# Two layers on one core: routing rows from one product stage, three steps moved between engines, four new instruction orders, constant products at both ends

## The chip, the cores and the metric

The kernel runs on one core of one Trainium2 chip. A core has a matrix engine (TensorE, PE in the profile), a vector engine (VectorE, DVE), an activation engine (ScalarE, ACT), a general engine (GpSimd, POOL) and a queue engine (SyncE, SP) that issues most of the DMAs. Each engine runs its own list of instructions strictly in the order written, and the lists meet at semaphores. The metric is the time of one execution on the device, in microseconds (us).

## The reference, cut to what matters

The input is 8 batches of 128 tokens by 128 features, and 8 contexts of 128 by 96. Two layers follow, each a cross-attention and a feed-forward part, always with a layer norm without gain in front and the input added behind:

```python
x = x + _L0_xattn_ref(_layernorm(x), ctx_768, Wv, bv, Wt, bt)       # cosine of two projections
x = x + _L0_ffn_ref(_layernorm(x), router_w, ..., wq, wk, wv, wo)   # mixture of 4 attention experts
x = x + _L1_xattn_ref(_layernorm(x), ctx_768, Wq, ..., Wo, bo)      # 16-head cross-attention
x = x + _L1_ffn_ref(_layernorm(x), w_gate, w_up, w_down)            # gated FFN, inputs and weights rounded to 4-bit floats
```

In the expert part each token goes to the two experts with the highest router probability. An expert is a 16-head attention over the tokens that chose it, and its output is weighted by the token's probability:

```python
probs = softmax(x @ router_w + router_b); _, top2 = top_k(probs, 2)
for e in range(4):
    member = (top2 == e).any(-1)
    att = softmax(where(member_of_key, q[e] @ k[e].T * 0.5, -1e9))
    out += where(member, probs[:, e], 0) * ((att @ v[e]) @ wo[e])
```

In the last part every 16 neighbouring values of the normed input, and of the hidden row, share a scale (their largest absolute value over 6) and are rounded to a grid.

## The kernel before, in words

Everything stays on the chip between the loads at the start and the eight stores at the end. A batch is one tile of 128 tokens. The work is cut in named steps, each a function of the batch b (or of the front group g) under each engine's block, and each engine's list is a sequence of calls of these steps written out by hand: PE from line 526, POOL from 807, ACT from 1093, DVE from 1436. Nothing but the lists and the semaphore waits at the head of each step sets the order. PSUM's eight banks (four pairs) are given out in PE's list: the number in a call such as `front_sel(0, 5)` is the bank, and `take` (line 154) makes PE wait until the bank's last reader has signalled.

**Front.** Three groups of batches, `FRONTS = ((0,), (1, 2, 3), (4, 5, 6, 7))`. ACT takes mean and square sum of x (`front_stats`), POOL makes the reciprocal deviation by a power and the shift (`front_rstd`), ACT applies them (`front_n1`), PE transposes (`front_n1T`), projects (`front_fv`, and `front_ft` for the context), multiplies (`front_dots`) and sums squares (`front_nrm`); DVE and POOL make the cosine (`front_nsq`, `front_rn`, PE's `front_rt`, `front_cos`), and POOL adds x (`front_x1`). The second norm goes the same way up to the transposed `n2T`. `front_logits` on PE and DVE, an exponential on ACT (`front_probs`) and `front_route` on DVE give each token's rank of each expert, and from it `sel` (12 columns a batch: first choice, second choice, and a large negative number where the expert is not chosen) and the weights `w_sel`. Routing is then turned in two product stages: `front_rows` transposes `sel` to rows (a product, copied by ACT to `sel_rows`), and `front_sel` spreads these rows over 128 partitions by three products with `pick_bf`, copied by ACT to `selT`.

**Experts.** For each batch: projections q, k and v; POOL masks q with `selT` (`moe_qbf`, `moe_qslots`) and makes key masks (`moe_keys`); PE forms the scores of a bf16 copy (`moe_max`), DVE takes the row maxima of each half pair (line 1330) into `comb`, whose other columns hold the choice (`moe_comb`); PE turns `comb` (`moe_mv`); then exact scores with maxima subtracted (`moe_scores`, lines 373 and 377), exponentials on ACT (line 1006), values and sums on PE (387, 399), weights, output and `moe_x2`.

**Cross-attention and FFN.** Per batch in the same manner: norm, q and k with heads masked, maxima on DVE (line 1365), clipped scores (1377), exponentials (1067), values and sums (485, 488), `cross_att`, `cross_out`, `cross_x3`. Then the fourth norm (`tail_stats` on ACT, `tail_rstd` on POOL, the norm itself on DVE in `tail_n4`, line 1142), block scales and rounding shared by DVE and POOL, transposes, gate and up products, tanh, and the same rounding of the hidden row (`tail_hidden*`, `hidden_up`, `hidden_back`), the transpose `tail_hiddenT` (516), the product `tail_down` (523), `tail_result` and a store by SP.

`warm(at, n)` (line 170) issues n products of a constant with itself into a bank that nobody reads. 82 of them stand in the first part of PE's list.

Of the kernel before, what the change touches and what calls it, by code (L numbers as in the profile page):

```python
# [20 lines left out]
def mixed_layers_kernel(  # L21
# [9 lines left out]
    G = 4  # L31
# [13 lines left out]
    with ExitStack() as stack:  # L45
# [3 lines left out]
        def psum(name, shape, dt=F32):  # L49
# [9 lines left out]
        earlier, slot_rank = sb("earlier", [P, E, E]), sb("slot_rank", [P, 2, E])  # L59
# [15 lines left out]
        pick_bf, pick = sb("pick_bf", [R, 3, P], BF16), sb("pick", [R, P])  # L75
# [10 lines left out]
        sel, w_sel = sb("sel", [P, B, R], BF16), sb("w_sel", [P, B, R])  # L86
        sel_rows, w_rows = sb("sel_rows", [R, B, P], BF16), sb("w_rows", [R, B, P])
# [9 lines left out]
        over, ties = sb("over", [P, F, E, E]), sb("ties", [P, F, E, E])  # L97
# [51 lines left out]
        def _(pe):  # L149
# [125 lines left out]
            def front_rows(g, at):  # L275
                pe.wait_ge(s["routed"], g + 1)
                ps = take("rows", g, at, (s["rows_s"], g + 1))
                for k, b in enumerate(FRONTS[g]):
                    last = mm(ps[0:R, k * P:(k + 1) * P], sel[:, b, :], ident_bf[:], start=True, stop=True)
                last.then_inc(s["rows_ps"], 1)  # L280

            def front_wrows(g, at):
                pe.wait_ge(s["routed"], g + 1)
# [30 lines left out]
            def moe_q(b, at):  # L314
                if b == 0:
                    pe.wait_ge(s["wq_s"], 1)
                    pe.wait_ge(s["split_s"], 1)
# [160 lines left out]
            def cross_values(b, at):  # L478
                if b == 0:
                    pe.wait_ge(s["late"], 1)  # L480
# [45 lines left out]
            warm(6, 8); front_cT(0, 6); warm(6, 7); setup_cos(6); front_ft(0, 6); front_n1T(0, 7); warm(6, 1)  # L526
            front_fv(0, 6); warm(6, 3); front_dots(0, 6); front_nrm(0, 7); front_cT(1, 4); setup_bv(5); warm(7, 4)
# [3 lines left out]
            front_wrows(0, 2); cross_kv(0, 4); front_sel(0, 5); front_wsel(0, 2); cross_kv(1, 4); setup_ffn(0, 7)  # L531
            front_cT(2, 5); warm(0, 6); moe_max(0, 0, 0, 1); warm(0, 17); moe_max(0, 1, 0, 1); warm(6, 6)
            front_ft(2, 6); warm(5, 4); front_n2T(1, 5); moe_mv(0, 2); front_logits(1, 6); moe_q(1, 5); moe_k(1, 6)
            front_n1T(2, 5); moe_scores(0, 0, 0, 1); front_rows(1, 6); front_fv(2, 4); moe_q(2, 5); front_dots(2, 4)
            front_sel(1, 6); moe_scores(0, 1, 0, 1); front_nrm(2, 6); moe_values(0, 0, 4); moe_max(1, 0, 0, 1)
            moe_k(2, 6); front_sel(2, 7); moe_values(0, 1, 4); front_wrows(1, 6); moe_max(1, 1, 0, 1)
            front_rt(2, 7); moe_v(1, 6); moe_q(3, 4); front_sel(3, 6); front_wsel(1, 7); moe_v(2, 4); moe_mv(1, 6)
            moe_max(2, 0, 0, 1); moe_sums(0, 7); setup_ffn(1, 6); moe_scores(1, 0, 0, 2); moe_max(2, 1, 1, 3)
            moe_spread(0, 0); setup_ffn(2, 2); front_n2T(2, 3); moe_mv(2, 6); moe_scores(1, 1, 0, 2)
            front_logits(2, 6); moe_values(1, 0, 7); moe_k(3, 6); moe_sums(1, 4); front_rows(2, 6)  # L540
            moe_scores(2, 0, 0, 1); moe_values(1, 1, 6); moe_v(3, 7); moe_max(3, 0, 0, 2); moe_q(4, 2)
            moe_values(2, 0, 6); moe_scores(2, 1, 0, 1); moe_k(4, 7); moe_out(0, 4); moe_spread(1, 7)
            moe_sums(2, 4); moe_max(3, 1, 0, 1); front_sel(4, 6); cross_n3T(0, 7); moe_values(2, 1, 5)
            cross_q(0, 6); moe_out(1, 7); moe_max(4, 0, 0, 1); moe_mv(3, 6); moe_spread(2, 7)
            moe_scores(3, 0, 0, 2); moe_q(5, 6); cross_n3T(1, 7); cross_max(0, 0, 1); cross_q(1, 7)
            front_wrows(2, 6); moe_scores(3, 1, 0, 2); moe_max(4, 1, 1, 3); moe_values(3, 0, 0)
            cross_scores(0, 1, 2); moe_sums(3, 6); moe_mv(4, 7); cross_shifts(0, 0); moe_k(5, 1)
            cross_shifted(0, 0); cross_shifted(0, 1); moe_values(3, 1, 7); moe_out(2, 6); moe_scores(4, 0, 0, 1)
            cross_values(0, 6); cross_max(1, 0, 2); front_wsel(2, 7); front_sel(5, 2); cross_out(0, 6)
            moe_spread(3, 3); moe_v(4, 7); moe_max(5, 0, 0, 2); cross_shifts(1, 2); cross_kv(2, 7); moe_q(6, 2)  # L550
            moe_values(4, 0, 7); moe_scores(4, 1, 0, 1); cross_scores(1, 2, 3); cross_n3T(2, 0); moe_k(6, 1)
            cross_shifted(1, 0); moe_sums(4, 2); moe_max(5, 1, 0, 2); cross_shifted(1, 1); cross_q(2, 3)
            front_sel(6, 0); cross_values(1, 6); moe_mv(5, 7); cross_max(2, 0, 2); moe_out(3, 3)
            moe_values(4, 1, 7); moe_max(6, 0, 0, 2); cross_shifts(2, 2); cross_kv(3, 3); moe_v(5, 7)
            moe_scores(5, 0, 0, 1); cross_n3T(3, 7); front_sel(7, 4); moe_q(7, 5); cross_out(1, 6); moe_v(6, 0)
            cross_scores(2, 1, 3); moe_scores(5, 1, 0, 2); cross_shifted(2, 0); cross_q(3, 0); cross_shifted(2, 1)
# [943 lines left out]
```

## Time and profile before

| | |
|---|---|
| runs | 269.56, 269.86 and 270.29 us, median 269.86 |
| profiled execution | 269.67 us, its span 267.9 us |
| mean granted TensorE clock | 0.962 of full speed |
| busy | PE 228.5, DVE 195.2, ACT 147.5, POOL 142.5 us |
| DMA | 3.91 MB, nearly all in the first 30 us |

The span runs from the first to the last instruction. A step's line number is that of the instruction inside it; copies by ACT all have line 837. A product of two f32 operands shows as two matmuls. In a timeline row the first number is the start, the second the time to the end of the group's last instruction, xN the count of merged instructions, and the bracket tells how long the engine was idle before and what ended that.

### The profile page before, as it was taken

Reading aid. Unit: us, or ns where it says so; the run is one execution under the profiler, and the core shown is the slowest. Engines: PE = TensorE matmul, PEld = TensorE weight load, DVE = VectorE, ACT = ScalarE, POOL = GpSimd, SP = SyncE. Lnnn points to the kernel's source line nnn. Section 1 sums busy time; section 2 is a strip of 40 time slices with the busy share of each in tenths; the row PEclk is TensorE's granted clock in tenths of the full one; section 3 lists DMA queues with packets and bytes.
Section 4 is the critical chain, followed back from the end, with each engine's and each line's share of the span. In section 5 each row is a group of like instructions: output and inputs, shape, how many; then the busy total and the mean of one; then the engine's idle time right before and its main releaser. Section 6 shows DMA issues by size and latency. Waiting matters only on the chain.

```text
span 267.9 us, 7814 instructions
## 1 busy us (share of the span) xinstructions
PE 228.5 (85%) x3003; PEld 161.0 (60%) x3003; DVE 195.2 (73%) x416; ACT 147.5 (55%) x380; POOL 142.5 (53%) x213
## 2 busy tenths in 40 slices
PE   6787988999989998899987989899999988766453
PEld 3444965777766677577675567577576664453322
DVE  8762586408748458765789599888998999969880
ACT  5534378884885565756662873743668256243010
POOL 8365359289833039014819693308458758254521
PEclk9999799999999999999999999999999999979775
DMA  5501200000000000000000000000000000000000
GB/s 145 137 25 51 79 0 4 0 2 0 2 2 4 2 2 1 2 2 2 2 2 4 0 2 2 2 4 4 0 4 2 12 10 2 10 13 0 11 21 10
DMA packets 7891, 3.91 MB, mean 15 GB/s; under 512 B 2230, under 2 KB 7856, under 8 KB 7856
## 3 DMA queue, kind: packets, MB, share of 16 engines
q1 hardware_dynamic: 6272, 2.63, 3.7%
q10 hardware_dynamic: 1584, 0.79, 1.0%
q8 instruction: 25, 0.41, 0.6%
q14 instruction: 10, 0.08, 0.1%
HBM read 2.89 MB, written 0.52 MB: 13 GB/s over the span
## 4 chain that ended last, share of the span: by engine, by line
PE 53%; DVE 20%; issue 10%; POOL 10%; ACT 6%; POOLq 0%; ACTq 0%; DVEq 0%
PE pair L310 6%; PE pair L373 5%; PE pair L174 4%; PE pair L399 3%; PE pair L387 3%; PE pair L485 3%; DVE pair L1377 2%; PE pair L488 2%; DVE shift_f L1365 2%; PE pair L335 2%; PE pair L421 2%; ACT p_sb L1006 2%; PE pair L308 2%; DVE recx L1384 2%; POOL q_slot L730 2%
## 5 line engine op out<-in xcount | busy, mean ns | idle before, releaser
L1330 DVE TENSOR_REDUCE comb<-pair 128x8 bf16<-128x1024 f32 x32 | 37.8, 1224 | 5.8 <-PE pair L350 5.8
L1006 ACT ACTIVATE p_sb<-pair 128x1024 f32<-128x1024 f32 x32 | 31.9, 1021 | 11.7 <-PE pair L377 11.5
L721 POOL TENSOR_TENSOR q_bf<-q_sb,selT 128x512 bf16<-128x512 f32 x16 | 18.6, 1172 | 7.8 <-ACT selT L837 5.7
L1377 DVE TENSOR_SCALAR pair<-pair 128x1024 f32<-128x1024 f32 x16 | 19.2, 1227 | 4.3 <-PE pair L463 4.3
L1365 DVE TENSOR_REDUCE shift_f<-pair 128x8 f32<-128x1024 f32 x16 | 18.9, 1218 | 2.1 <-PE pair L449 2.0
L174 PE MATMUL pair<-ident 128*128 128x256 bf16 x82 | 14.9, 332 | 6.5 <-POOL ident L646 1.6
L373 PE MATMUL pair<-q_slot,k_sb 32*128 32x256 f32 x256 | 18.3, 399 | 1.7 <-POOL keys_bf L740 0.7
L730 POOL TENSOR_TENSOR q_slot<-q_sb,selT 128x512 f32<-128x512 f32 x16 | 18.2, 1157 | 0.6 <-ACT selT L837 0.6
L1067 ACT ACTIVATE px<-pair 128x1024 f32<-128x1024 f32 x16 | 16.1, 1026 | 4.2 <-PE pair L474 3.9
L387 PE MATMUL pair<-p_sb,v_sb 128*32 128x256 f32 x256 | 17.1, 384 | 1.1 <-ACT p_sb L1006 1.1
L399 PE MATMUL pair<-p_sb,den_rows 128*32 128x128 f32 x512 | 15.6, 274 | 0.3 <-ACT p_sb L1006 0.3
L373 PEld LDWEIGHTS pair<-q_slot,k_sb 32*128 32x128 f32 x256 | 11.9, 184 | 6.5 <-issue 5.7
L791 POOL TENSOR_TENSOR h_v<-hidden,h_rec 128x352 f32<-128x352 f32 x8 | 6.3, 792 | 17.5 <-DVE h_rec L1230 17.5
L174 PEld LDWEIGHTS pair<-ident 128*128 128x128 bf16 x82 | 8.4, 114 | 11.6 <-ACT vt L907 2.2
L637 POOL TENSOR_TENSOR ln_rstd<-ln_var,neg_half 128x1 f32<-128x1 f32 (+2 forms) x22 | 14.1, 640 | 1.8
L485 PE MATMUL pair<-px,vx 128*32 128x128 f32 x256 | 14.0, 294 | 1.2 <-ACT px L1067 1.2
L399 PEld LDWEIGHTS pair<-p_sb,den_rows 128*32 128x32 f32 x512 | 13.6, 110 | 2.0 <-issue 0.8
L747 POOL TENSOR_TENSOR x<-x,bo 128x128 f32<-128x128 f32 x8 | 3.7, 459 | 19.6 <-DVE x L1360 19.5
L766 POOL TENSOR_TENSOR qx_heads<-qx,head_mask 128x512 f32<-128x512 f32 x8 | 8.3, 1040 | 10.6 <-PE pair L463 6.7
L488 PE MATMUL pair<-px,sums 128*32 128x128 f32 x256 | 13.7, 287 | 0.0
L842 ACT ACTIVATE junk<-x 128x128 f32<-128x128 f32 x24 | 7.4, 308 | 9.9 <-DVE x L1360 7.9
L1264 DVE TENSOR_SCALAR norm_sq<-pair 128x2 f32<-128x2 f32 (+2 forms) x3 | 0.5, 163 | 16.1 <-PE pair L250 16.1
(260 smaller groups left out, 633.6 us busy)
## 6 DMA issues: line engine op xcount, KB each, us to landing
out_dram<-result SPq DMA_DIRECT2D x8, 64.0 KB, 1.6
wq_load<-in_L_ffn_wq_dram ACTq DMA_DIRECT2D x1, 256.0 KB, 2.9
wk_load<-in_L_ffn_wk_dram ACTq DMA_DIRECT2D x1, 256.0 KB, 4.1
wv_sb<-in_L_ffn_wv_dram ACTq DMA_DIRECT2D x1, 256.0 KB, 4.3
wo_sb<-in_L_ffn_wo_dram SPq DMA_DIRECT2D x16, 16.0 KB
x_sb<-in_x_dram SPq DMA_DIRECT2D x1, 256.0 KB, 4.2
x_sb<-in_x_dram SPq DMA_DIRECT2D x1, 192.0 KB, 3.0
c_sb<-in_ctx_dram SPq DMA_DIRECT2D x1, 192.0 KB, 5.6
```

What stands on the lines that cost most here:

```text
L174: mm(bank[at][:, 0:2 * P], ident[:].bitcast(BF16)[:, 0:P], ident[:].bitcast(BF16), start=True, stop=True)
L373: mm(ps[i // 2][:, i % 2, gi * 2 * P:(gi + 1) * 2 * P], k_sb[rows_of(i), b % 2, 2 * gp + gi, :], q_slot[rows_of(i), b % 2, :, 2 * gp + gi, ...
L387: last = mm(ps[rows_of(i), gi * 2 * P:(gi + 1) * 2 * P], v_sb[:, b % 2, 4 * i + 2 * gp + gi, :], p_sb[:, 2 * gp + i // 2, i % 2, gi, :], s ...
L399: last = mm(ps[rows_of(i), 0:P], den_rows[:, 4 * slot + g].rearrange("p a c -> p (a c)"), p_sb[:, 2 * (g // 2) + i // 2, i % 2, g % 2, slo ...
L485: mm(ps[rows_of(i), 0:P], vx[:, b % 2, i, R * j:R * j + R], px[:, i // 2, i % 2, j, :], start=j == 0, stop=j == G - 1, skip_group_check=True)
L488: last = mm(ps[rows_of(i), P:2 * P], sums[:, j, :], px[:, i // 2, i % 2, j, :], start=False, stop=j == G - 1, skip_group_check=True)
L721: pool.tensor_tensor(q_bf[:, b % 2, slot], q_sb[:, b % 2], selT[:, b, slot, :].unsqueeze(1).to_broadcast([P, G, P]), ALU.mult).then_inc(s[ ...
L730: done = pool.tensor_tensor(q_slot[:, b % 2, slot], q_sb[:, b % 2], selT[:, b, slot, :].unsqueeze(1).to_broadcast([P, G, P]), ALU.mult)
L1006: act.activation(p_sb[:, 2 * gp + r].rearrange("p k a t -> p (k a t)"), pair_row[home["s", b, gp][r]], ACT.Exp).then_inc(s["exp_s"], 1)
L1330: dve.tensor_reduce(comb[:, b % 2, slot, 2 * r:2 * r + 2, :, 0].rearrange("p i g -> p (i g)"), pair[home["mx", b, slot][r]][:].rearrange(" ...
L1365: dve.tensor_reduce(shift_f[:, 8 * r:8 * r + 8], pair[home["xm", b][r]][:].rearrange("p k (j s) -> p (k j) s", j=G), AX.X, ALU.max, negate ...
L1377: dve.tensor_scalar(ps, ps, -CLAMP, CLAMP, ALU.max, ALU.min).then_inc(s["clip_s"], 1)
```

## The change

1. Routing by one product stage. `sel` becomes three blocks of 32 columns, in which DVE writes the choice already repeated (8 columns for each expert). `front_sel` takes its transpose by 12 products of 32 columns, one for each block and each group of 32 partitions. `front_rows`, its copy, `pick_bf` and `slot_rank` go. `front_route` compares the unnormalised exponentials, sums `over` and `ties` in one reduction, and signals `routed`; the normalisation and `w_sel` become a step of their own, `front_weights`, with its own semaphore. The shift by the largest logit becomes the bias of ACT's exponential, one instruction for each batch.
2. The first group's addition of x moves from POOL's `front_x1` to DVE's `front_cos`. POOL keeps groups 1 and 2.
3. The fourth norm's application moves from DVE to ACT (`tail_n4`), with a third POOL step in `rstd` for the shift. `moe_comb` moves from DVE to ACT.
4. POOL's `setup_late` is split in `setup_den`, `setup_spread` and `setup_sums`, each with its semaphore, and stands later in POOL's list.
5. All four lists are reordered, with new banks. PE's list has 56 constant products up to the first experts' work, and 67 between the last batches' steps, where there were none.

SP's list is the same.

```diff
             def front_sel(b, at):
-                pe.wait_ge(s["picks"], 1)
-                pe.wait_ge(s["rows_s"], FRONT_OF[b] + 1)
+                if b == 0:
+                    pe.wait_ge(s["masks"], 1)
+                pe.wait_ge(s["routed"], FRONT_OF[b] + 1)
                 ps = take("sel", b, at, (s["sel_s"], b + 1))
                 for q in range(3):
-                    last = mm(ps[:, q * P:(q + 1) * P], pick_bf[:, q, :], sel_rows[:, b, :], start=True, stop=True)
+                    for i in range(G):
+                        last = mm(ps[rows_of(i), q * P:(q + 1) * P], sel[:, b, q, :], ident_bf[:], start=q == 0, stop=True,
+                                  skip_group_check=True)
                 last.then_inc(s["sel_ps"], 1)
...
-            warm(6, 8); front_cT(0, 6); warm(6, 7); setup_cos(6); front_ft(0, 6); front_n1T(0, 7); warm(6, 1)
...
-            front_ft(1, 7); front_rt(0, 6); warm(6, 10); front_n1T(1, 6); warm(6, 3); front_fv(1, 6); warm(6, 4)
-            front_dots(1, 6); warm(6, 7); front_n2T(0, 6); warm(7, 2); front_nrm(1, 7); front_logits(0, 6)
-            moe_k(0, 4); moe_q(0, 6); front_rt(1, 7); moe_v(0, 4); setup_out_bias(6); front_rows(0, 5)
...
-            front_cT(2, 5); warm(0, 6); moe_max(0, 0, 0, 1); warm(0, 17); moe_max(0, 1, 0, 1); warm(6, 6)
...
+            warm(6, 11); front_cT(0, 6); warm(7, 8); front_n1T(0, 7); setup_cos(4); warm(6, 3); front_ft(0, 6)
+            warm(6, 4); front_fv(0, 6); warm(6, 3); front_dots(0, 6); front_nrm(0, 7); front_cT(1, 4); warm(6, 10)
+            front_ft(1, 6); warm(7, 6); front_rt(0, 7); front_n1T(1, 4); warm(6, 3); front_fv(1, 6); warm(6, 4)
+            front_dots(1, 6); front_n2T(0, 7); setup_bv(4); front_logits(0, 7); front_nrm(1, 5); setup_ffn(0, 6)
+            moe_q(0, 7); front_sel(0, 6); front_rt(1, 4); moe_k(0, 6); front_wrows(0, 7); setup_ffn(1, 5)
+            warm(0, 4); moe_max(0, 0, 0, 1); cross_kv(0, 6); front_wsel(0, 7); moe_v(0, 4); front_cT(2, 5)
+            moe_max(0, 1, 0, 1); front_ft(2, 7); cross_kv(1, 6); setup_out_bias(5); moe_mv(0, 7); front_n2T(1, 5)
...
+            tail_gate(4, 2); cross_shifted(7, 0); tail_hiddenT(3, 7); cross_shifted(7, 1); tail_n4T(5, 0)
+            warm(6, 4); cross_values(7, 6); tail_gate(5, 0); warm(6, 3); cross_out(7, 6); tail_down(3, 7)
...
+            tail_n4T(7, 6); warm(6, 4); tail_down(4, 6); tail_gate(7, 0); tail_hiddenT(5, 7); warm(6, 3)
+            tail_down(5, 6); tail_hiddenT(6, 7); warm(6, 3); tail_down(6, 6); warm(6, 12); tail_hiddenT(7, 6)
+            warm(6, 3); tail_down(7, 6)
...
-                if which < 4:
-                    link(last)
-                    last = pool.tensor_tensor(ln_shift[at], ln_mean[at], ln_rstd[at], ALU.mult)
+                link(last)
+                last = pool.tensor_tensor(ln_shift[at], ln_mean[at], ln_rstd[at], ALU.mult)
...
-            setup(); setup_late(); front_rstd(0); front_sq(0); front_rn(0); front_rstd(1); weights_up(0)
...
+            setup(); front_rstd(0); front_sq(0); front_rstd(1); front_rn(0); weights_up(0); front_rstd2(0)
+            front_sq(1); weights_back(0); front_rn(1); moe_qbf(0, 0); front_x1(1); moe_keys(0); moe_qbf(0, 1)
+            weights_up(1); front_rstd2(1); moe_qslots(0); setup_sums(); setup_spread(); cross_k_heads(0)
+            setup_den(); front_rstd(2); moe_qbf(1, 0); moe_keys(1); moe_qbf(1, 1); moe_qslots(1); weights_back(1)
...
-                act.activation(probs[:, 0:n, :], logits[:, 0:n, :], ACT.Exp).then_inc(s["probs_s"], 1)
+                for k in range(n):
+                    last = act.activation(probs[:, k, :], logits[:, k, :], ACT.Exp, bias=n_max[:, k:k + 1])
+                last.then_inc(s["probs_s"], 1)
...
+            def tail_n4(b):
+                act.wait_ge(s["rstd4"], b + 1)
+                if b >= 1:
+                    act.wait_ge(s["n4q_s"], b)
+                norm_apply(n4[:], x3[:, b, :], 4, b).then_inc(s["n4_s"], 1)
...
+            loads(); front_stats(0); front_n1(0); setup_heads(0); setup_cos(); front_cT(0); setup_heads(1)
+            front_ft(0); front_n1T(0); front_fv(0); front_stats(1); front_stats(2); front_stats(3); front_dots(0)
+            front_cT(1); front_n1(1); front_n1(2); front_n1(3); front_ft(1); front_n1T(1); front_stats2(0)
+            front_fv(1); front_n2(0); front_n2T(0); front_dots(1); front_probs(0); setup_ffn(0); moe_comb(0)
+            front_sel(0); moe_q(0); moe_k(0); front_wrows(0); setup_ffn(1); front_stats2(1); front_stats2(2)
...
+            weights_scales(0); front_cos(0); weights_round(0); front_logits(0); front_nsq(1); front_route(0)
+            setup_bv(); front_weights(0); front_cos(1); weights_scales(1); moe_max(0, 0, 0); setup_bq1()
...
+            tail_hidden_round(5); tail_n4_round(7); tail_hidden(6); tail_hidden_scales(6); tail_hidden_round(6)
+            tail_result(4); tail_hidden(7); tail_hidden_scales(7); tail_result(5); tail_hidden_round(7)
+            tail_result(6); tail_result(7)
```

## Rows read from the trace of the kernel before

**Rows 1.** The page, busy time by engine and the chain that ended last, by engine

```profile
PE 228.5 (85%) x3003; PEld 161.0 (60%) x3003; DVE 195.2 (73%) x416; ACT 147.5 (55%) x380; POOL 142.5 (53%) x213
...
PE 53%; DVE 20%; issue 10%; POOL 10%; ACT 6%; POOLq 0%; ACTq 0%; DVEq 0%
```

**Rows 2.** Four stretches: length, busy us of each engine (instructions), clock, DMA share, GB/s

```profile
0.00:39.60 39.60, 32.49 (x181) 21.68 (x181) 25.50 (x87) 19.29 (x68) 21.30 (x41) 0.96 0.27 74
39.60:77.90 38.30, 35.07 (x441) 25.57 (x442) 22.07 (x44) 29.93 (x82) 28.80 (x32) 1.00 0.01 2
77.90:218.60 140.70, 129.99 (x2052) 92.70 (x2052) 110.15 (x196) 84.15 (x192) 70.42 (x106) 1.00 0.01 3
218.60:267.90 49.30, 30.93 (x334) 21.02 (x333) 37.52 (x89) 14.10 (x40) 22.01 (x36) 0.83 0.04 10
```

**Rows 3.** Timeline of ACT: start us, length us, instruction [idle before]

```profile
21.75 0.30 ACT L842 ACTIVATE junk<-x 128x128 f32<-128x128 f32 x1
...
27.07 0.28 ACT L837 ACTIVATE n2T<-pair 128x128 f32<-128x128 f32 x1 [0.76 <-PE pair L264]
...
36.67 0.50 ACT L837 ACTIVATE selT<-pair 128x384 bf16<-128x384 f32 x1
...
105.11 0.49 ACT L847 ACTIVATE n<-x,ln_shift,ln_rstd 128x128 f32<-128x128 f32 x1 [1.51 <-POOL ln_shift L640]
```

**Rows 4.** Timeline of POOL, start

```profile
4.77 1.08 POOL L661 TENSOR_SCALAR_AFFINE_SELECT spread_rows<-spread_rows 128x512 f32<-128x512 f32 x1
...
6.84 0.76 POOL L637 TENSOR_TENSOR ln_rstd<-ln_var,neg_half 128x1 f32<-128x1 f32 x1
```

**Rows 5.** Timeline of DVE, routing of batch 0 and first maxima

```profile
32.90 0.16 DVE L1312 TENSOR_SCALAR sel<-rank 128x4 bf16<-128x4 f32 x1
...
39.62 2.36 DVE L1330 TENSOR_REDUCE comb<-pair 128x8 bf16<-128x1024 f32 x2 [0.66 <-PE pair L350]
```

**Rows 6.** Timeline of PE, first 80 us

```profile
18.37 2.31 PE L174 MATMUL pair<-ident 128*128 128x256 bf16 x10 [0.83 <-DVE cosine L1280]
...
27.18 1.50 PE L250 MATMUL pair<-ones,vt_sq 64*128 64x1 f32 x12
...
29.21 1.91 PE L310 MATMUL pair<-n2T,wk_sb 128*128 128x128 f32 x8
...
40.90 2.03 PE L174 MATMUL pair<-ident 128*128 128x256 bf16 x17 [1.34 <-DVE comb L1330]
...
66.22 1.05 PE L310 MATMUL pair<-n2T,wq_sb 128*128 128x128 f32 x8
...
77.93 1.15 PE L373 MATMUL pair<-q_slot,k_sb 32*128 32x256 f32 x16 [0.34 <-ACT p_sb L1006]
```

**Rows 7.** Groups by line: shapes, count | busy us, mean ns | idle before

```profile
L1142 DVE TENSOR_SCALAR n<-x,ln_mean,ln_rstd 128x128 f32<-128x128 f32 x8 | 4.6, 577 | 0.0
...
L1322 DVE COPY comb<-sel 128x16 bf16<-128x16 bf16 x16 | 3.5, 282 | 1.1 <-PE pair L359 1.1
...
L847 ACT ACTIVATE n<-x,ln_shift,ln_rstd 128x128 f32<-128x128 f32 x16 | 7.3, 487 | 3.9 <-POOL ln_shift L640 3.6
...
L399 PE MATMUL pair<-p_sb,den_rows 128*32 128x128 f32 x512 | 15.6, 274 | 0.3 <-ACT p_sb L1006 0.3
...
L302 PE MATMUL pair<-sel_rows,pick_bf 32*128 32x128 bf16 x24 | 2.7, 216 | 0.8 <-DVE comb L1330 0.8
```

**Rows 8.** All of line 1142: min/median/max ns, first and last start

```profile
L1142 DVE TENSOR_SCALAR n<-x,ln_mean,ln_rstd x8: 337/342/1302, 134.6 to 245.7; 128x128 f32<-128x128 f32 x8
```

**Rows 9.** Chain of waits, last 53 us: start us, us, what

```profile
219.30 0.22 PE pair L488 x8
...
238.51 0.43 PE pair L485 x8
...
262.28 0.92 PE pair L516 x3
...
263.86 1.64 PE pair L523 x6
```

More of the change, by code:

```diff
@@ L273, in front_logits @@
                 last.then_inc(s["lg_ps"], 1)
[L275 to L280, printed above, removed]
             def front_wrows(g, at):
-                pe.wait_ge(s["routed"], g + 1)
+                pe.wait_ge(s["weighted"], g + 1)
                 ps = take("wrows", g, at, (s["wrows_s"], g + 1))
@@ L536, in _ @@
[L536 to L540, printed above, removed]
@@ L546, in _ @@
[L546 to L550, printed above, removed]
@@ L551, in _ @@
[L551 to L555, printed above, removed]
@@ new lines, in _ @@
+            moe_spread(2, 7); moe_q(5, 2); moe_max(4, 0, 0, 2); moe_out(2, 6); moe_scores(3, 1, 0, 1)
+            front_sel(6, 7); moe_k(5, 6); cross_scores(0, 0, 2); cross_n3T(1, 7); cross_shifts(0, 2); moe_v(4, 3)
+            cross_shifted(0, 0); moe_sums(3, 7); cross_q(1, 6); cross_shifted(0, 1); moe_max(4, 1, 0, 1)
+            moe_values(3, 0, 6); moe_q(6, 7); cross_max(1, 0, 2); front_wrows(2, 2); moe_mv(4, 6)
+            moe_values(3, 1, 7); moe_max(5, 0, 0, 1); cross_values(0, 6); moe_scores(4, 0, 0, 2); moe_spread(3, 7)
@@ L987, in moe_k, with moe_comb @@
                 copy(k_sb[:, b % 2].rearrange("p g t -> p (g t)"), ps).then_inc(s["k_s"], 1)
+            def moe_comb(b):
+                if b == 0:
+                    act.wait_ge(s["zeroed"], 2)
+                act.wait_ge(s["routed"], FRONT_OF[b] + 1)
+                if b >= 2:
+                    act.wait_ge(s["mv_ps"], b - 1)
+                for slot in range(2):
+                    last = copy(comb[:, b % 2, slot, :, :, 4],
+                                sel[:, b, slot].rearrange("p (e x) -> p e x", e=E)[:, :, 0].unsqueeze(1).to_broadcast([P, G, E]))
+                last.then_inc(s["comb_s"], 1)
             def moe_v(b):
@@ L1296, in front_route, with front_weights @@
                     dve.wait_ge(s["zeroed"], 1)
-                pr, ov, ti = probs[:, 0:n], over[:, 0:n], ties[:, 0:n]
+                by_other = probs[:, 0:n].unsqueeze(2).to_broadcast([P, n, E, E])
+                by_self = probs[:, 0:n].unsqueeze(3).to_broadcast([P, n, E, E])
+                over, ties = ahead[:, 0:n, :, 0:E], ahead[:, 0:n, :, E:2 * E]
+                dve.tensor_tensor(over, by_other, by_self, ALU.is_gt)
+                link(dve.tensor_tensor(ties, by_other, by_self, ALU.is_equal))
+                link(dve.tensor_tensor(ties, ties, earlier[:].unsqueeze(1).to_broadcast([P, n, E, E]), ALU.mult))
+                link(dve.tensor_reduce(rank[:, 0:n], ahead[:, 0:n], AX.X, ALU.add))
+                rows = lambda q: sel[:, lo:lo + n, q].rearrange("p k (e x) -> p k e x", e=E)
+                for q in range(2):
+                    dve.tensor_scalar(rows(q), rank[:, 0:n].unsqueeze(3).to_broadcast([P, n, E, HD]), float(q), None,
+                                      ALU.is_equal)
+                dve.tensor_scalar(rows(2)[:, :, :, 4], rank[:, 0:n], 2.0, -BIG, ALU.is_ge, ALU.mult
+                                  ).then_inc(s["routed"], 1)
+            def front_weights(g):
+                n, lo = len(FRONTS[g]), FRONTS[g][0]
+                dve.wait_ge(s["routed"], g + 1)
+                pr = probs[:, 0:n]
                 link(dve.tensor_reduce(e_sum[:, 0:n], pr, AX.X, ALU.add))
```

347 lines of the change are left out of this document (156 added, 191 removed).

## The prediction, made before the changed kernel was run

> **What bounds the kernel now.** I read the page first: TensorE is busy 228.5 of 267.9 us, and the chain of work that ended last lies 53% on it [rows 1]. Then I cut the span in four stretches [rows 2]. Up to 39.6 us, where VectorE takes its first maximum of the expert scores, TensorE is busy 32.5 us, but much of that is constant products: it waits for a chain of small steps. From 39.6 to 77.9 the pipeline fills. From 77.9 to 218.6 TensorE is busy 130.0 of 140.7 us: that stretch is bound by it, with VectorE second (110.2). The last 49.3 us are bound by VectorE (37.5 busy) and by waits; TensorE's clock is at 0.83 in the mean there. So work taken off an engine in the third stretch pays little; steps taken off the chain before the first maximum pay in full if the later stretches keep their length. The profiled execution took 269.67 us, 1.77 more than its span, and stands 0.19 below the median of 269.86. The sum is made against 269.67.
>
> **The ramp, from the start to the scores of batch 1.** Here I followed the new lists of the four engines, with the durations of the trace, step by step; what follows is where the lead appears. The milestones of before are [rows 3 to 6].
> - POOL's setup of den_rows, spread_rows and sums ends at 6.6 us (its last large piece is L661, 4.77 + 1.08), and the first norm's power starts behind it at 6.84 [rows 4]. It moves behind moe_qslots(0), so the power can start near 5 and n1(0) 1.8 us earlier. That buys nothing: ACT now holds setup_heads, setup_cos and cT behind n1(0), the Wv and Wt loads arrive as before, and fv(0) comes out 0.2 us later. rn(0) now queues behind the norm of three batches on POOL, and x1(0) on DVE ends about when POOL's did before. Lead: 0. The setup costs about 4.6 us of POOL later; I find qbf(1,0) then waiting for ACT's copy of sel(1), with POOL free 2.8 us earlier. If that cover were gone, the 4.6 would shift batch 1.
> - stats2(0) started at 21.75 [rows 3], because ACT had n1T(1) ahead of it, and PE stood with ten constant products (2.31 us) behind the wait for cosine, ahead of n1T(1) [rows 6]. The ten now stand ahead of rt(0). stats2(0) starts near 19.4: lead 2.4.
> - The copy of n2T(0) was at 27.07 [rows 3]. ACT now does it ahead of the dots of front 1, and seven constant products ahead of it are gone: 22.7, lead 4.4.
> - routed was set by L1312, 32.90 + 0.16 [rows 5]. Logits now precede the 12 norm products (1.50 us, [rows 6]); the scales of down_load (four steps, some 1.3 us by my count), which stood on DVE between logits and routing, go behind the first cosines; sum, reciprocal and product (three small steps of some 0.2) and w_sel go behind routed; the shift by n_max becomes ACT's bias, and one of the two additions goes. ACT's exponentials rise from 3 to 8, one for batch 0. routed comes near 26.2: lead 6.9.
> - selT's copy was at 36.67 [rows 3]: rows product, its copy, the pick product. One product stage stays, and it stands right behind moe_q(0): 27.1, lead 9.5.
> - The first maximum was at 39.62 [rows 5]. moe_k(0) now comes behind sel(0): 31.0, lead 8.6.
> - From there, 17 constant products (2.03 us) between the two maxima's products are gone [rows 6], and by my walk max(1,0) comes some 8 us earlier than before, with about the same useful TensorE work done. Further on, sums(0), spread(0) and out(0) are already done when scores(1,1) start near 66.9, which before started at 77.93 [rows 6]: lead 11.0.
>
> My walk has TensorE at full clock. Before, moe_k(0) took 1.91 us where moe_q(3) took 1.05 [rows 6], and moe_q(0) with the two bias products lost the rest of about 1.5. I keep that loss: the ramp is worth **11.0 - 1.5 = 9.5 us**. Ends: 6 if several hand-offs of 0.1 to 0.2 us that I left out add up, 11 if the clock holds.
>
> **The third stretch.** I take **0**. TensorE is idle 10.7 us in it [rows 2]: that is the most that a better order gives, and a worse one may cost the same. Parts: front_sel goes from 24 products to 96 on four column parts each. Sixty-four products of that layout (L399) take 15.6/8 = 1.95 us, so 12 take 0.37, against 2.7/8 = 0.34 for three of L302 [rows 7]. I take that row, as its layout is the same; if the parts did not overlap at all, four times 2.7 is 10.8, +8.1 in all, and the rows product saves under 1. On DVE the norm's step goes (8 x 577 = 4.6 us) and comb's copies (16 x 282 less their overlap = 3.5) [rows 7]; both were beside TensorE's work in this stretch. On ACT they cost 8 x 487 = 3.9 and about 16 x 0.2 = 3.2; it was busy 84 of 140.7 us [rows 2], so there is room. New waits there: tail_n4 holds ACT for POOL's rstd4, comb holds it for routed and for the mv product of two batches before; behind them queue the exponentials that TensorE's values and sums wait for (rival 3). SP's list is untouched; its one wait, on zeroed, is met as before.
>
> ScalarE's norm step took 487 ns, DVE's 577 in the mean [rows 7]. The Trainium skill, "ScalarE: Activation LUTs", section "Rules for kernel authors", says that adds and multiplies belong on VectorE, not on ScalarE. By that rule the move costs; with the 342 ns that is the median of DVE's steps [rows 8] it would be 8 x 0.145 = 1.2 us, and the sum 258.2. The mean of the trace speaks the other way, since POOL's work slows DVE's step.
>
> **The tail.** Four terms.
> - cross_values(7) ran at half clock, 0.43 us for eight products that take 0.22 at full [rows 9], eight times on the chain: 1.6 us. The new list has constant products ahead of it (4, and 2 earlier); I count the 1.6 as gained.
> - The norm's step leaves DVE for the last three batches: 3 x 0.577 = 1.7.
> - rstd4 gets a third POOL step and the hand-off to ACT: 0.4 lost once, on batch 7.
> - At the very end hiddenT(7) and down(7) ran at half clock, 0.92 and 1.64 us [rows 9]; at full they would save 1.2. But bank 6 is free for the twelve constant products ahead of hiddenT(7) only when result(6) is done, which DVE now does behind the last rounding; twelve take about 1.4 (0.12 each, by 17 in 2.03), hidden_q is ready 0.9 before they end, and the three ahead of down(7) cost 0.4. Together about 0.
>
> Sum: 1.6 + 1.7 - 0.4 + 0 = **2.9 us**. Ends: -1.5, if the clock is low in spite of them, as the twelve then take 2.8 by the ten in 2.31; +4.5.
>
> **Sum.** 269.67 - 9.5 - 0 - 2.9 = 257.3; I say **257 us**, span 255.2.
>
> **Rivals.**
> 1. Half of the lead is given back: the third stretch was bound by DVE's clips, maxima and by the order, not only by TensorE's work, and the lead ends up as idle time at waits. For it: DVE is busy 110 of 140.7 us there, and the chain has 20% on DVE. Against: TensorE's 130. 257 + 5 = 262.
> 2. The third stretch tightens: two thirds of the 10.7 us idle go, as batch 0 leaves the expert stage much earlier in the new lists and its cross-attention fills gaps: 257 - 7 = 250. Against: nothing in the trace shows that the gaps are ones that other work can fill.
> 3. Slower: ACT's queue becomes what TensorE waits for. ACT gets 16 more steps that wait for another engine, with exponentials behind them. The 16 norm steps that it has waited 3.9 us in all [rows 7], 0.24 each; the longest wait for POOL was 1.51 [rows 3]. At that price for all 16, 257 + 24 = 281. It decides from 12.7/16 = 0.8 us of exposed wait per step on.
> 4. The constant products don't hold the clock: the 1.6 and the 1.2 stay lost and the twelve cost 2.8 instead of 1.4: 257 + 4.2 = 261.
> 5. The change doesn't do what it says: the ramp's lead only piles up at the first point where TensorE is the bound, since the same products remain: 269.5. Against: by my walk, at 66.9 us the useful products done are those that before had done at 77.9.
>
> **How the numbers follow.** Forecast 0.50 (its own range 252.5 to 261), rival 1 0.15, rival 2 0.15, rival 3 0.07, rival 4 0.10, rival 5 0.03. Under about 0.3% (0.8 us) no change can be told. Faster: 0.50 + 0.15 + 0.15 + 0.10 = 0.90; same 0.03; slower 0.07. The range 249.5 to 265 holds the forecast, rivals 1 and 4 and over half of rival 2: 0.82.
>
> **What would show it.** In the changed profile: the first L1330-like maximum on DVE near 31 us (walk right between 29.5 and 33); the first product of scores(1,1) near 67 to 69; the same work after that in 141 us or so up to the last moe_x2; cross_values(7) at 0.22 us per eight, and granted clock 1.00 in the last 25 us. A first maximum after 36 us makes the walk wrong; a lead at 68 us that is gone at the last moe_x2 is rival 1; ACT waiting for POOL's ln_shift over 0.8 us at each tail_n4 is rival 3; a clock of 0.5 in the last 10 us is rival 4.

## The result, and the profile after

The changed kernel took 259.0 us in the median (256.3 to 259.2), the kernel before 269.9 beside it (269.6 to 270.3): a ratio of 0.957, 95% interval 0.947 to 0.967. Some executions fall into a longer state, here one of four on either side (262.0 and 275.5 us), and are left out of all medians and ratios. The profiled execution took 256.26 us, its span 254.4; it is the fastest of all runs of the changed kernel, so its leads are the best case. Forecast were 257 and 255.2. The total came out near, but its three terms did not, as the same milestones show.

| where | before | after | lead | forecast lead |
|---|---|---|---|---|
| first maximum | 39.62 | 34.77 | 4.9 | 8.6 |
| scores(1,1) | 77.93 | 70.21 | 7.7 | 9.5, after the clock |
| last moe_x2 | 218.65 | 205.53 | 13.1 | 9.5 |
| end of span | 267.9 | 254.4 | 13.5 | 12.7 |

The page of the changed kernel, span, busy time, granted clock in 40 slices and the chain by engine (against [rows 1]), and then stretches cut at its own milestones, with the columns of [rows 2]:

```profile
span 254.4 us, 8038 instructions
...
PE 228.7 (90%) x3108; PEld 163.6 (64%) x3108; DVE 189.9 (75%) x384; ACT 150.7 (59%) x406; POOL 143.7 (56%) x220
...
PEclk9978699999999999999999999999999998899799
...
PE 69%; DVE 15%; issue 7%; ACT 5%; POOL 3%; ACTq 1%; POOLq 0%; DVEq 0%
```
```profile
0.00:34.80 34.80, 28.62 (x175) 19.78 (x175) 21.04 (x74) 17.84 (x62) 16.10 (x32) 0.85 0.31 84
34.80:70.21 35.41, 33.63 (x450) 24.66 (x450) 22.48 (x40) 27.22 (x78) 26.94 (x36) 1.00 0.01 2
70.21:205.53 135.32, 130.08 (x2115) 93.22 (x2118) 108.35 (x186) 89.67 (x225) 76.11 (x112) 1.00 0.01 3
205.53:254.40 48.87, 36.35 (x382) 25.92 (x372) 37.99 (x89) 16.02 (x45) 24.53 (x43) 0.93 0.04 11
```

Read the third line against the third of [rows 2]: TensorE is busy 130.1 us in both, and the stretch is 5.4 us shorter. What went is idle time, half of the 10.7 us that the prediction named as the most. The waits in it show the same. First TensorE's longest waits of the kernel before in that stretch, then those of the changed kernel (waiting line, releaser: us, times, longest):

```profile
PE pair L345 <- DVE shift_f L1365: 1.4, 1, 1.4
PE pair L387 <- ACT p_sb L1006: 1.1, 2, 0.8
PE pair L441 <- ACT p_sb L1006: 0.8, 1, 0.8
PE pair L302 <- DVE comb L1330: 0.8, 1, 0.8
PE pair L373 <- POOL keys_bf L740: 0.7, 1, 0.7
```
```profile
PE pair L417 <- issue: 1.0, 1, 1.0
PE pair L369 <- issue: 0.9, 3, 0.4
PE pair L341 <- issue: 0.5, 3, 0.2
PE pair L472 <- DVE pair L1386: 0.4, 2, 0.2
PE pair L447 <- DVE hidden L1421: 0.4, 1, 0.4
```

The waits for results of VectorE, ScalarE and GpSimd are what shrank.

In the ramp the leads arise where the walk put them (statistics of batch 0 at 18.90 for the 19.4 forecast, n2T's copy at 22.91 for 22.7), and then TensorE's clock falls. Its timeline in the changed kernel, and a window that holds the fall:

```profile
20.90 0.93 PE L242 MATMUL pair<-vt 64*128 64x128 f32 x6
...
23.62 2.71 PE L250 MATMUL pair<-ones,vt_sq 64*128 64x1 f32 x12
...
27.33 1.92 PE L306 MATMUL pair<-n2T,wq_sb 128*128 128x128 f32 x8
29.18 0.51 PE L297 MATMUL pair<-ident_bf,sel 128*32 128x128 bf16 x12
29.62 1.34 PE L257 MATMUL pair<-ident,rnorm 128*128 128x128 f32 x6
...
33.45 0.39 PE L346 MATMUL pair<-k_bf,q_bf 32*128 32x128 bf16 x16
```
```profile
23.80:30.30 6.50, 6.50 (x39) 5.96 (x40) 2.07 (x17) 1.71 (x6) 2.57 (x3) 0.50 0.38 102
```

The norm products take 2.71 us, against 1.50 before [rows 6]. Ahead of the fall TensorE had stood idle for 0.80 us at 19.6 and 0.72 at 21.8. And when the product of the first maximum ended at 33.8, VectorE was still at the scales of down_load, two of whose small steps took 0.65 and 0.75 us where they took 0.18 before (timeline of VectorE):

```profile
33.10 0.65 DVE L1234 TENSOR_SCALAR h_scale<-h_absmax 128x22 f32<-128x22 f32 x1
33.78 0.29 DVE L1235 RECIPROCAL h_rec<-h_scale 128x22 f32<-128x22 f32 x1
34.11 0.75 DVE L1236 TENSOR_SCALAR h_rec<-h_rec 128x22 f32<-128x22 f32 x1
34.77 1.22 DVE L1339 TENSOR_REDUCE comb<-pair 128x8 bf16<-128x1024 f32 x1
```

### The profile page after: what moved, and what is told of

It reads as the page before. It is cut to its first block, busy times and chain, and to the rows that moved or that the text cites. A ratio compares the mean times of both kernels' runs of the same rounds, so it can differ in the third digit from the quotient of the medians.

```text
span 254.4 us, 8038 instructions
## 1 busy us (share of the span) xinstructions
PE 228.7 (90%) x3108; PEld 163.6 (64%) x3108; DVE 189.9 (75%) x384; ACT 150.7 (59%) x406; POOL 143.7 (56%) x220
## 4 chain that ended last, share of the span: by engine, by line
PE 69%; DVE 15%; issue 7%; ACT 5%; POOL 3%; ACTq 1%; POOLq 0%; DVEq 0%
PE pair L369 6%; PE pair L383 6%; PE pair L395 6%; PE pair L306 5%; PE pair L407 3%; DVE pair L1386 3%; PE pair L174 3%; PE pair L483 3%; PE pair L419 3%; PE pair L486 2%; PE pair L331 2%; PE pair L461 2%; PE pair L341 2%; PE pair L250 2%; PE pair L304 2%
## 5 line engine op out<-in xcount | busy, mean ns | idle before, releaser
L174 PE MATMUL pair<-ident 128*128 128x256 bf16 x123 | 20.4, 310 | 8.7 <-DVE result L1442 2.3
L634 POOL TENSOR_SCALAR ln_var<-ln_sq 128x1 f32<-128x1 f32 (+2 forms) x22 | 4.3, 196 | 37.0 <-ACT junk L844 37.0
L174 PEld LDWEIGHTS pair<-ident 128*128 128x128 bf16 x123 | 12.3, 110 | 15.7 <-DVE result L1442 3.0
L722 POOL TENSOR_TENSOR q_bf<-q_sb,selT 128x512 bf16<-128x512 f32 x16 | 18.6, 1164 | 5.1 <-ACT q_sb L973 2.5
L383 PE MATMUL pair<-p_sb,v_sb 128*32 128x256 f32 x256 | 17.1, 384 | 0.0
L848 ACT ACTIVATE n<-x,ln_shift,ln_rstd 128x128 f32<-128x128 f32 x24 | 11.4, 491 | 5.0 <-POOL ln_shift L637 2.6
L383 PEld LDWEIGHTS pair<-p_sb,v_sb 128*32 128x32 f32 x256 | 7.1, 109 | 5.8 <-issue 2.4
```

Source lines behind the costliest of these rows:

```text
L174: mm(bank[at][:, 0:2 * P], ident[:].bitcast(BF16)[:, 0:P], ident[:].bitcast(BF16), start=True, stop=True)
L383: last = mm(ps[rows_of(i), gi * 2 * P:(gi + 1) * 2 * P], v_sb[:, b % 2, 4 * i + 2 * gp + gi, :], p_sb[:, 2 * gp + i // 2, i % 2, gi, :], s ...
L722: pool.tensor_tensor(q_bf[:, b % 2, slot], q_sb[:, b % 2], selT[:, b, slot, :].unsqueeze(1).to_broadcast([P, G, P]), ALU.mult).then_inc(s[ ...
```

## The experiments

Medians are of 4 to 6 runs (11 of e11); ratios are to the kernel before on the same chip. e1 to e8 ran on one chip, e9 to e11 on another and e12 on a third, so e9, e10 and e12 are better compared with e1 by their ratios.

| run | us | ratio, 95% interval |
|---|---|---|
| e1 changed kernel again | 259.3 | 0.962 [0.957, 0.967] |
| e2 no tail constants | 258.4 | 0.961 [0.956, 0.965] |
| e3 ramp constants | 256.8 | 0.953 [0.948, 0.957] |
| e4 comb and norm back on VectorE | 262.6 | 0.975 [0.969, 0.982] |
| e5 e3 without tail constants | 256.9 | 0.952 [0.947, 0.957] |
| e6 before, comb and norm on ScalarE | 276.1 | 1.026 [1.021, 1.031] |
| e7 before, one-stage routing | 270.3 | 1.001 [0.996, 1.006] |
| e8 comb back | 260.4 | 0.966 [0.962, 0.970] |
| e9 ramp reordered | 258.3 | 0.958 [0.952, 0.965] |
| e10 norm back | 261.4 | 0.972 [0.966, 0.977] |
| e11 before, comb on ScalarE | 269.6 | 1.000 [0.997, 1.003] |
| e12 queue at the first maximum | 256.1 | 0.946 [0.940, 0.951] |

**e1, unaltered.** 

> The changed kernel once more, unaltered, as the base of the three kernels beside it. Its four runs so far lie between 256.3 and 262.0 us. Theory (the size of the gain is the program's own): median within 257.5 to 260, and a profile with the milestones of the first one within 1 us: first maximum near 34.8, the second half of batch 1's scores near 70.2, the last second residual near 205.5. Rival (the first profile was a lucky execution): the median above 260, and the last second residual past 208.

The size of the gain repeats: 259.3. The profile started later: x1(0) at 20.1 and not 18.6, with TensorE at half clock from 8.6 to about 18 us, and each milestone 1.3 to 1.5 us later up to the last moe_x2 (206.8), outside the 1 us that was expected. The middle is the same length in both (135.3 us from scores(1,1) to the last moe_x2). At the end twelve constant products ran at half clock and held the last transposes (chain of waits):

```profile
250.27 2.48 PE pair L174 x12
252.75 0.66 PE pair L514 x3
```

**e2, tail constants out.**

```
-  cross_shifts(7, 4); warm(7, 2); cross_out(6, 7)
-  warm(6, 4); cross_values(7, 6); tail_gate(5, 0); warm(6, 3); ...
+  cross_shifts(7, 4); cross_out(6, 7)
+  cross_values(7, 6); tail_gate(5, 0); ...
```

> The changed kernel without the 67 constant products that stand among the last products of batches 5 to 7. Theory (they hold the clock): the eight products of the last cross_values go from 0.22 to about 0.43 us per set, 1.7 us in all, the last twelve-product gap before the final pair is empty but the final transposes and products run at the lower clock, worth about 1.2 us; the whole comes out 1.5 to 3 us slower than the changed kernel, its last stretch at a granted clock of about 0.83 as before. Rival (the constant products cost what they give back, since most stand in front of a product that is waited for): within 0.7 us of the changed kernel, with the clock lower all the same. By the rival the tail gained nothing from them.

The rival came out: 0.9 us less by the medians and 0.3 by the ratios, neither clear of noise, and not 1.5 to 3 more. The clock is lower at the end (1.42 us for the last down's six products, 0.83 with the constants), yet the last cross_values is at full clock without them, and the first half of the one ahead of it at half. Timeline of this run, two sets of cross_values(6) and two of (7):

```profile
217.42 0.66 PE L483 MATMUL pair<-px,vx 128*32 128x128 f32 x8
217.85 0.66 PE L486 MATMUL pair<-px,sums 128*32 128x128 f32 x8
...
226.25 0.40 PE L486 MATMUL pair<-px,sums 128*32 128x128 f32 x8
226.46 0.40 PE L483 MATMUL pair<-px,vx 128*32 128x128 f32 x8
```

From start to start, 0.43 us a set and then 0.21. In the changed kernel it is so too: (6) takes 0.43 a set at 215 us, (7) 0.22 at 224. The half clock moved one batch ahead; it was not removed.

**e3, constants where the ramp was idle.**

```
-  warm(6, 3); front_fv(1, 6); warm(6, 4)
-  front_dots(1, 6); front_n2T(0, 7); setup_bv(4); front_logits(0, 7)
+  warm(6, 3); warm(5, 2); front_fv(1, 6); warm(5, 7)
+  front_dots(1, 6); warm(5, 6); front_n2T(0, 7); setup_bv(4); warm(5, 2); front_logits(0, 7)
```

> The changed kernel with 17 constant products put where TensorE stood idle between 18.4 and 23.4 us (in a bank that is free there, so that they wait for nothing), in place of 4 that waited for the eviction of the first factor. Theory (the lower clock of 24 to 30 us took the lead that the prediction's walk had given the ramp): the clock stays at 1.00 there, the twelve norm products of batches 1 to 3 take 1.5 us and not 2.7, routing ends near 26 and not 27.6, the copy of the selection near 27.5 and not 29.7, the first maximum starts between 31.5 and 33 and not at 34.8; the kernel is 1 to 2.5 us faster. Rival (the first maximum is set by VectorE, where the scale steps of the weights stand ahead of it until 34.8): routing earlier by 1.5 us, the first maximum unchanged within 0.6 us, and the time the same within 0.7 us.

The theory held in the time and in the distances: 2.5 us less than e1. The norm products take 1.50, and from x1(0) to the first maximum it is 13.3 us, where the changed kernel needs 16.2 (e1 16.2). Routing's last step starts 7.6 us after x1(0) and not 8.8. The points of time were not met (first maximum at 33.4, for 31.5 to 33), since x1(0) came at 20.1 here, as in e1, and not at 18.6. Timeline and clock of e3:

```profile
25.09 1.50 PE L250 MATMUL pair<-ones,vt_sq 64*128 64x1 f32 x12
...
27.10 1.05 PE L306 MATMUL pair<-n2T,wq_sb 128*128 128x128 f32 x8
28.08 0.35 PE L297 MATMUL pair<-ident_bf,sel 128*32 128x128 bf16 x12
```
```profile
23.00:31.00 8.00, 7.39 (x67) 6.16 (x65) 3.92 (x22) 3.60 (x10) 6.00 (x6) 1.00 0.36 97
```

**e4, e8, e10: the work that left VectorE, taken back.** In e4 both, in e8 the comb copies, in e10 the norm's step.

```
-  (ScalarE) moe_comb(b); ... tail_n4(b)
+  (VectorE) moe_comb(b); moe_max(b, 0, 0)      # e4, e8 (comb(0) behind the first four maxima)
+  (VectorE) tail_n4(b): n4 = (x3 + mean) * rstd, then the scales     # e4, e10
```

> The changed kernel with two pieces of work taken back from ScalarE to VectorE: the copies of the selection into the comb (16 instructions) and the normalization ahead of the expert layer (8). Queue orders are otherwise as they are. Theory (the 5.4 us that the long middle stretch gained, all of it idle time of TensorE, come from the new order of the queues): 0 to 1.5 us slower than the changed kernel, the last second residual within 1.5 us of 205.5. Rival (they come from relieving VectorE): 4 to 6 us slower, the last second residual at 209 to 211, with TensorE waiting for VectorE's reductions again.

> The changed kernel with the 16 comb copies alone back on VectorE; the normalization stays on ScalarE. Theory (the comb copies stand between maxima that TensorE waits for, 16 times, so they carry the larger part of the 4.2 us that both together cost): 2 to 3.5 us slower than the changed kernel. Rival (the normalization carries it, as it stands ahead of a rounding chain): under 1 us slower.

> The changed kernel with the normalization ahead of the expert layer alone back on VectorE (8 instructions); the comb copies stay on ScalarE. Theory (what is left of the 4.2 us of both together after the 1.1 us of the comb copies): 2.5 to 3.5 us slower than the changed kernel, with the loss before the last second residual. Rival (the two cost only together): under 1 us slower.

Against e1 (259.3) both cost 3.2 us, the comb alone 1.1 (not clear of noise), the norm alone 2.0 by the medians and 2.6 by the ratios. The 4.2 us of the last two expectations is the median over all six runs of e4; the table's 262.6 gives 3.2. e4 fell between its theory (0 to 1.5) and its rival (4 to 6); its last second residual, 210.1, and the waits below are the rival's, relief of VectorE. For e8 the theory missed, as the cost is under 2; for e10 the loss is at the lower edge of its 2.5 to 3.5, and 0.9 us of it lies behind the last second residual (49.8 us from there to the end, 48.9 in the changed kernel).

The stretch that gained, from scores(1,1) to the last moe_x2, shows it best. It is 135.3 us in the changed kernel, e1, e2 and e3, 136.0 in e8, 136.8 in e10 and 138.6 in e4, against 140.7 before, with TensorE busy 130.0 to 130.2 us in all of them and its clock at 1.00. So of the 5.4 us relief carries 3.3, and the new lists with the other edits carry 2.1. e10's and e4's stretch, with the columns of [rows 2]:

```profile
70.02:206.80 136.78, 130.10 (x2111) 93.15 (x2114) 110.27 (x191) 87.62 (x220) 76.11 (x112) 1.00 0.01 3
```
```profile
71.48:210.10 138.62, 130.08 (x2108) 93.20 (x2111) 113.58 (x200) 86.28 (x208) 75.19 (x112) 1.00 0.01 3
```

The line of moe_x2 (min/median/max ns, first and last start) in the changed kernel, e10 and e4:

```profile
L1369 DVE TENSOR_TENSOR x<-pair,x x8: 275/281/293, 64.7 to 205.5; 128x128 f32<-128x128 f32 x8
```
```profile
L1369 DVE TENSOR_TENSOR x<-pair,x x8: 273/280/292, 64.5 to 206.8; 128x128 f32<-128x128 f32 x8
```
```profile
L1379 DVE TENSOR_TENSOR x<-pair,x x8: 273/282/292, 65.0 to 210.1; 128x128 f32<-128x128 f32 x8
```

First to last: 140.8, 142.3 and 145.1 us (e4 has a fall of the clock near 64 us, as e2 has, where it is 141.7: some 0.9 of it). TensorE's waits in e4 name VectorE again, 1.6 us of them a wait for the maxima that the copies delay (0.6 in e8); the other two stand in e10's waits as well:

```profile
PE pair L369 <- DVE comb L1349: 1.6, 1, 1.6
...
PE pair L447 <- DVE hidden L1432: 1.0, 1, 1.0
PE pair L434 <- DVE att L1404: 0.7, 1, 0.7
```

**e6, e11: the same moves in the kernel before.** In e6 both, in e11 the comb copies alone, at the same places of ScalarE's list.

```
-  (VectorE) moe_comb(b); ... tail_n4: norm_apply(n4, x3, 4, b)
+  (ScalarE) front_sel(1); moe_comb(1); ... moe_mv(5); moe_comb(7)
+  (ScalarE) tail_stats(b); two items; tail_n4(b)      # e6 alone
```

> The kernel before, in its own orders, with two pieces of work moved from VectorE to ScalarE as in the changed kernel: the 16 copies of the selection into the comb, each behind an item of ScalarE's list after which its data are there, and the normalization ahead of the expert layer (with GpSimd's third step for it). Theory (relieving VectorE is what shortens the middle): 2.5 to 4.5 us faster than the kernel before, nearly all between the second half of batch 1's scores and the last second residual, 140.7 us before. Rival (the relief pays only in an order that was made for it; here the same work lands in ScalarE's chain): within 1 us of the kernel before, or slower.

> The kernel before, in its own orders, with the comb copies alone moved to ScalarE, at the places they had in the run where both moved (that run was 2.6 per cent slower). Theory (that loss comes from the normalization, which there waits on ScalarE for GpSimd's third step and holds ScalarE's queue): within 1 us of the kernel before. Rival (the copies in ScalarE's queue cost it): 3 us or more slower.

In the order of before, the relief makes the kernel 2.6% slower, and the comb alone changes nothing (1.000). By the difference it is the norm's step, or the two together; the norm's step alone was not run in these lists. Waits of VectorE and ScalarE in e6 between 76 and 224 us:

```profile
DVE n_absmax L1243 <- ACT n L846: 4.0, 3, 2.4
```
```profile
ACT n L846 <- POOL ln_shift L639: 3.3, 3, 1.6
```

ScalarE stands at the norm until GpSimd's third step is done, with exponentials behind it, and VectorE waits for ScalarE. These waits are not the whole loss: from scores(1,1) to the last moe_x2 e6 takes 148.3 us, 7.6 more than before, of which 3.9 are TensorE's busy time, at a recorded clock of 0.97. The wait is the prediction's rival 3, in a list where the step stands too early. In the changed kernel's lists the norms wait too, yet TensorE's longest waits of the middle stretch, above, name none of them. A later place in the old list was not tried.

**e7, one-stage routing in the kernel before.**

```
-  front_rows(g): rows = sel.T;  front_sel: pick_bf[:, q, :] x sel_rows
+  front_sel: sel[:, b, q, :] x ident_bf, four column parts
```

> The kernel before, in its own orders, with the routing rows by one product stage alone (twelve products straight from the selection, no rows product and no copy of it, the weights computed behind). Theory (this is the ramp's largest single lead): the copy of the selection of batch 0 about 2 us earlier than 36.7, the first maximum near 37.5 to 38, the kernel 1 to 2.5 us faster as the middle passes a lead on. Rival (the first maximum waits for other work then, GpSimd's masked queries or the clock): the first maximum within 0.6 us of 39.6 and the time within 0.7 us.

The rival held in the time: 1.001. Its first maximum can't be told: the profiled execution took 274.8 us, was 2.5 us behind the kernel before at n2T's copy already (29.55) and has its first maximum at 43.9. So only the order in its queues is read from it. VectorE and then TensorE:

```profile
36.22 0.17 DVE L1293 TENSOR_SCALAR sel<-rank 128x4 bf16<-128x4 f32 x1
```
```profile
37.69 1.02 PE L331 MATMUL pair<-wv_sb,n2T 128*128 128x512 f32 x2
38.64 1.06 PE L194 MATMUL pair<-wo_sb,bv_spread 128*32 128x128 f32 x8
...
40.49 0.35 PE L297 MATMUL pair<-ident_bf,sel 128*32 128x128 bf16 x12
```

The selection is there at 36.4, and its products wait 4.1 us in TensorE's list behind projections and the output bias. A stage removed from a chain gives nothing while the next step has its old place in a queue.

**e5, e9, e12: towards a faster version.** e5 is e3 with e2's edit. e9 and e12 change queues of e3:

```
e9   front_rt(0, 7) ahead of front_ft(1, 6), 6 constants ahead of it and not 10; sel ahead of setup_ffn
e12  VectorE: front_route(0); front_nsq(1) / moe_max(0, 0, 1); weights_scales(1)
e12  TensorE: front_sel(0, 6); moe_k(0, 5); front_rt(1, 4);  both: weights_up(1) behind moe_qslots(0)
```

(e9 holds e12's edits of VectorE and GpSimd too, moves moe_k(0) as e12 does, and has ScalarE's statistics of batch 0 ahead of n1T(1) and its comb(0) and setup_ffn(0) later.)

> The changed kernel with both edits at once: the 17 constant products in the idle places of the ramp, and none of the 67 in the tail. Theory (the two are at opposite ends and add): 2.5 us from the ramp and 0.9 from the tail, as measured each by itself, so 255.5 to 256.5 us, first maximum near 33.4. Rival (the tail constants repay as soon as the ramp is held, since the clock then falls later): no faster than with the ramp constants alone, 256.9 us or above.

> The kernel of the ramp's constants (256.9 us) with the ramp's queues reordered by what its trace shows waiting: the transposed norm of batch 0 ahead of the second time factor and behind 6 constant products and not 10, routing ahead of the norm readings of batches 1 to 3, the selection's products ahead of the expert weights' transposes, and the weights' second scale steps (2.2 us, which end just as the first maximum starts) behind two maxima. Theory (every microsecond of lead at the first maximum goes on to the end, as the middle is TensorE's own time): first maximum at 31 to 32 and not 33.4, time 254.5 to 255.5. Rival (the lead piles up in the middle, as other batches' work is not there yet): first maximum earlier by 1.5 us or more and the time within 0.7 us of 256.9.

> The kernel of the ramp's constants (256.9 us) with only the queues around the first maximum changed: VectorE routes ahead of the norm readings of batches 1 to 3 (which ended 0.7 us after the exponential was there), the key projection ahead of the rows product of batches 1 to 3, and the weights' second scale steps (2.2 us) behind two maxima. TensorE's order up to the norm products is as it was, so that nothing of the earlier ramp moves, unlike in the run that moved the transposed norm, where the gain at batch 0's first residual was spent behind constant products. Theory (the scale steps were what held the first maximum): first maximum at 31.5 to 32.5 and not 33.4, time 255 to 256.2. Rival (another wait takes their place, the rows product's cosine or GpSimd's masked query): first maximum within 0.5 us of 33.4, time within 0.7 us of 256.9.

e5: 256.9, no gain on e3, so the rival held; the 0.9 us of e2 may be chance. e9 missed both ways, 258.3 and a first maximum at 34.5. x1(0) came 1.6 us sooner than in e3 (18.5), but n2T's product stood behind dots(1) and six constants until 24.9, and the clock fell later on. e12 took 256.1; the first maximum is at 33.6, since the clock fell at 27 us in its profiled execution and its product and the cosines ahead of it ended at 33.4 to 33.5. That execution, 258.1 us, is the slowest of its six. The time fits the theory, the mechanism is not shown. e12 is the fastest measured, 0.946 against 0.962 for e1 with intervals apart; its lead on e3 is not shown, as theirs overlap.

## Why the prediction was right in the total and not in its terms

**Ramp, 9.5 taken, 7.7 in the profile.** The walk's steps up to n2T were within 0.5 us, and from the first maximum to scores(1,1) the lead grew by 2.8 us, 2.4 forecast. Two terms failed. The clock was put at 1.5 us; e3 shows that holding it is worth 2.9 us between x1(0) and the first maximum. And the walk said that the scales of down_load "go behind the first cosines" without asking what they are now ahead of: the first maximum, by about 1 us. So it came at 34.8, outside the 29.5 to 33 that the prediction named, and scores(1,1) at 70.2, outside 67 to 69.

**Third stretch, 0 taken, 5.4 gained.** The upper bound was right (10.7 us idle), the choice was not: 135.3 us up to the last moe_x2 and not 141. Rival 2, given 0.15, named a stretch that tightens because batch 0 leaves the expert stage early. Batch 0 did (first moe_x2 at 64.7, 95.4 before), but it does so in e4 too (65.0), where only 2.1 us are gained: at most that much is rival 2's, and that the early batch fills the gaps is not shown. The mistake was to call VectorE's and ScalarE's work "beside TensorE's". The stretch is TensorE's in the sum, but its longest idle pieces ended at waits for another engine. Relief carries 3.3 of the 5.4 us here and 3.2 of the whole gain (e4), and only in the new lists, since in the old ones it costs (e6). The remainder, e4's 0.975, is order and ramp. Which item of the order fills which gap was not separated, and the first residual on VectorE, the split setup and the exponential's bias were not run by themselves. Selection's 96 products cost what the row of the same layout said, 0.35 us for twelve at full clock against 0.37 forecast.

**The norm on ScalarE.** The prediction set the Trainium skill ("ScalarE: Activation LUTs", "Rules for kernel authors": adds and multiplies belong on VectorE) against the trace, which favoured the move. e10 measures it in place: the step back on VectorE costs 2.0 us, although VectorE's runs 556 ns and ScalarE's 491 in the mean, near equal. Where an engine has slack counts here, and e6 shows the move, made with the comb copies, losing where the slack was not used.

**Tail, 2.9 taken, 0.4 gained.** The 1.6 us of cross_values(7) came, and was lost again on cross_values(6); the constants were not its cause (e2). The 1.7 us of the norm was counted as full length (the three steps there had taken 0.78, 0.34 and 0.34), but in the tail ScalarE waits 1.97 us for GpSimd's n4q ahead of its last norm and VectorE waits 0.58 for ScalarE. "About 0" at the very end held in the first profile; e1 shows the other end named there, twelve constants at half clock.

The three misses are -1.8, +5.4 and -2.5: they cancel to within 1.1 us of span. In e1's profile, 259.25 us and so near the median, the terms are 6.4, 5.4 and -1.4, the misses -3.1, +5.4 and -4.3, and 2.0 us are lacking. The range was sound, the total partly luck. Rivals 1 and 5 fell, as the lead grows from 7.7 to 13.1 us after scores(1,1). Rival 3 did not decide here; its kind of wait appears in e6. Rival 4 was right about the tail: its 4.2 us were not reached in the first profile (2.5 under the forecast), but were in e1's.

## What to carry to other kernels

A stage that "TensorE bounds" still has its idle pieces: list who ends each of them before you say that a better order gains nothing. An edit to a chain is worth what the next step's place in its queue lets through: the routing stage and the relieved engine gave nothing or less than nothing in the old order. Constant products paid where TensorE would have idled ahead of critical work, and not in the tail.

## What the runs showed of the hardware

- The recorded clock can read 1.00 while products run at half speed: in e3 the window from 14.8 to 17.1 has 1.00, while ten constant products take 2.34 us in it. In the changed kernel ten took 2.09 at a recorded 0.56 (13.15 to 15.24 us), and at full clock sixteen took 1.91. The kernel before has it too: its ten products of 2.31 us [rows 6] stand at a recorded 1.00, so the 0.96 of its ramp [rows 2] is too high. The product's own time is the safer reading.

```profile
14.80:17.10 2.30, 2.30 (x13) 1.38 (x10) 1.34 (x4) 1.65 (x4) 2.14 (x5) 1.00 0.08 22
```
```profile
14.81 2.34 PE L174 MATMUL pair<-ident 128*128 128x256 bf16 x10
```

- Two executions of one program part in the first 20 us: the clock fell at 13.4 us in one and at 8.6 in the other, and x1(0) was at 18.6 and 20.1.
- Two of VectorE's steps on 22 columns took 0.65 and 0.75 us in the changed kernel (33.10 and 34.11) and ended 0.03 to 0.04 us after a pass of GpSimd over 384 or 512 columns; in e9 (37.34), with no such pass beside it, such a step took 0.18, as it did before (30.06) beside a GpSimd step on 6 columns. The reciprocal between them took 0.29 in all three. The passes, on GpSimd's timeline:

```profile
32.72 1.00 POOL L711 TENSOR_TENSOR x<-cosine,x_sb 128x384 f32<-128x384 f32 x1 [0.76 <-DVE cosine L1286]
33.67 1.15 POOL L741 TENSOR_TENSOR keys_bf<-shift_rows,selT 128x512 bf16<-128x512 bf16 x1
```
